# Norm floor on GpSimd, a second matrix by columns, map sums behind the first key logits

### What is the reference?

```python
kh = softmax(kh, axis=-1); qh = softmax(qh, axis=-2) * SCALE
context = einsum('bhdn,bhen->bhde', kh, vh)
out = einsum('bhde,bhdn->bhen', context, qh)
out = einsum('bcn,oc->bon', out, Wo) + bo[None, :, None]
norm = jnp.maximum(jnp.sqrt(jnp.sum(out * out, axis=1, keepdims=True)), 1e-12)
return out / norm * g * np.sqrt(DIM)
...
Z = logits / tau                       # 4 x 4 for each token
for _ in range(50):
    u = -logsumexp(Z + v[..., None, :], axis=-1)
    v = -logsumexp(Z + u[..., :, None], axis=-2)
H_res = exp(Z + u[..., :, None] + v[..., None, :])
...
x_norm = x * rsqrt(mean(x * x, axis=-1, keepdims=True) + RMS_EPS)
H_res_logits = (x_norm @ W_res.T).reshape(B, T, n, n) + H_res_base
```

### What does the change do?

The lower bound of the squared norm is taken by GpSimd, in front of its power, instead of by VectorE. The Sinkhorn matrix is exponentiated twice, the second time with rows and columns exchanged (`skq`), and the column half of an iteration reads that copy. The matrix products that sum the maps' weights, and the constants of VectorE and ScalarE, stand behind the first row of key logits instead of ahead of it.

```diff
-        SK_ACTS = 5 + 3 * -(-(SINKHORN_ITERS - 1) // REFRESH) + 1
+        SK_ACTS = 5 + 4 * -(-(SINKHORN_ITERS - 1) // REFRESH) + 1
...
-            w.wait_ge(s_const, 6)
-            w.wait_ge(s_small[4], 16)
-            for nt in range(NT):
-                t = nc.tensor.matmul(misc[:, 0:MAPS], chain_t[:, 0:P], wmap[:, nt, :], start=nt == 0, stop=nt == NT - 1)
-            t.then_inc(s_wsum, 1)
+            def sum_maps():
+
+                w.wait_ge(s_const, 6)
+                w.wait_ge(s_small[4], 16)
+                for nt in range(NT):
+                    t = nc.tensor.matmul(misc[:, 0:MAPS], chain_t[:, 0:P], wmap[:, nt, :], start=nt == 0, stop=nt == NT - 1)
+                t.then_inc(s_wsum, 1)
...
+                    if b == 0 and r == 0:
+                        sum_maps()
...
+            def constants():
+                w.wait_ge(s_small[0], 16)
+                nc.vector.tensor_scalar(bo_heads[:], bo_heads[:], 1.0 / HEADS, None, ALU.mult).then_inc(s_ready, 1)
+                w.wait_ge(s_small[2], 16)
+                nc.vector.tensor_scalar(g_rows[:], g_rows[:], float(C) ** 0.5, None, ALU.mult).then_inc(s_ready, 1)
+                w.wait_ge(s_sig, 1)
+                nc.vector.tensor_scalar(gates[:, 1:2], gates[:, 1:2], 1.0, None, ALU.add).then_inc(s_ready, 1)
+                w.wait_ge(s_ready, 3)
+                nc.vector.reciprocal(gates[:, 2:3], gates[:, 1:2]).then_inc(s_ready, 1)
+                w.wait_ge(s_ready, 4)
+                nc.vector.tensor_scalar(gates[:, 3:4], gates[:, 2:3], -1.0, 1.0, ALU.mult, ALU.add).then_inc(s_ready, 1)
+                w.wait_ge(s_wsum, 1)
+                nc.vector.tensor_copy(wsum[:], misc[:, 0:MAPS]).then_inc(s_ready, 1)
+                w.wait_ge(s_ready, 6)
+                w.wait_ge(s_small[1], 16)
...
-            def floor_pair(b, p):
-
-                n = b * PAIRS + p
-                w.wait_ge(s_sq, 2 * n + 2)
-                if n >= 2:
-                    w.wait_ge(s_rnorm, n - 1)
-                nc.vector.tensor_scalar(nrm[:, p % 2, 1, :], nrm[:, p % 2, 0, :], NORM_FLOOR * NORM_FLOOR, None,
-                                        ALU.max).then_inc(s_floor, 1)
-
...
-                        step(nc.vector.tensor_tensor(skw, skp, over_i(ska), ALU.mult))
-                        step(nc.vector.tensor_reduce(skr, by_column(skw), AX_X, ALU.add))
+                        if r == 0:
+                            w.wait_ge(s_ska, acts + 1)
+                        step(nc.vector.tensor_tensor(skw, skq, over_j(ska), ALU.mult))
+                        step(nc.vector.tensor_reduce(skr, skw, AX_X, ALU.add))
                         step(nc.vector.reciprocal(skb, skr))
                         yield
...
-                    w.wait_ge(s_ska, acts + 1)
+                    w.wait_ge(s_ska, acts + 2)
                     step(nc.vector.tensor_tensor(sku, sku, skr, ALU.add))
                     yield
-                    w.wait_ge(s_ska, acts + 2)
+                    w.wait_ge(s_ska, acts + 3)
                     step(nc.vector.tensor_tensor(skv, skv, skr, ALU.add))
                     step(nc.vector.tensor_tensor(skw, skz, over_i(sku), ALU.add))
                     step(nc.vector.tensor_tensor(skw, skw, over_j(skv), ALU.add))
                     yield
-                    acts += 3
+                    acts += 4
...
+                    if b == 0 and r == 0:
+                        constants()
...
-                    if i >= 7 and i % 2 and i < NT + 7:
-                        floor_pair(b, (i - 7) // 2)
...
                 function(skp, skw, ACT.Exp, d)
+                function(skq, by_column(skw), ACT.Exp, d)
...
                     function(skp, skw, ACT.Exp, d)
+                    if done < SINKHORN_ITERS:
+                        function(skq, by_column(skw), ACT.Exp, d)
...
-            w.wait_ge(s_small[3], 16)
-            nc.scalar.activation(gates[:, 1:2], gates[:, 0:1], ACT.Exp, scale=-1.0).then_inc(s_sig, 1)
...
+                    if b == 0 and r == 0:
+                        w.wait_ge(s_small[3], 16)
+                        nc.scalar.activation(gates[:, 1:2], gates[:, 0:1], ACT.Exp, scale=-1.0).then_inc(s_sig, 1)
...
-                w.wait_ge(s_floor, n + 1)
+                w.wait_ge(s_sq, 2 * n + 2)
                 if n >= 2:
                     w.wait_ge(s_scl, 2 * (n - 1))
+                nc.gpsimd.tensor_scalar(nrm[:, k, 1, :], nrm[:, k, 0, :], NORM_FLOOR * NORM_FLOOR, None,
+                                        ALU.max).then_inc(s_floor, 1)
+                w.wait_ge(s_floor, n + 1)
                 nc.gpsimd.tensor_tensor(nrm[:, k, 2, :], nrm[:, k, 1, :], half_power[:], ALU.pow).then_inc(s_rnorm, 1)
```

More of the change, by code:

```diff
@@ L379, in xattn_ffn @@
         nmur_all = sb("nmur_all", [P, NB * CT])
-        skz_all, skp_all, skw_all = (sb(n, [P, TMAX, STREAMS, STREAMS]) for n in ("skz", "skp", "skw"))
+        skz_all, skp_all, skq_all, skw_all = (sb(n, [P, TMAX, STREAMS, STREAMS]) for n in ("skz", "skp", "skq", "skw"))
         sku_all, skv_all, ska_all, skb_all, skr_all, bias_all = (
@@ L1006, in sinkhorn @@
                 acts = gr * SK_ACTS
-                skz, skp, skw, sku, skv, ska, skb, skr, bias, soft = (
-                    a[:, 0:T] for a in (skz_all, skp_all, skw_all, sku_all, skv_all, ska_all, skb_all, skr_all, bias_all,
+                skz, skp, skq, skw, sku, skv, ska, skb, skr, bias, soft = (
+                    a[:, 0:T] for a in (skz_all, skp_all, skq_all, skw_all, sku_all, skv_all, ska_all, skb_all, skr_all, bias_all,
                                         soft_all))
@@ L1333, in sinkhorn, with by_column @@
                 T = GROUPS[gr] * CT
-                skp, skw, ska, skb, skr = (a[:, 0:T] for a in (skp_all, skw_all, ska_all, skb_all, skr_all))
+                skp, skq, skw, ska, skb, skr = (a[:, 0:T] for a in (skp_all, skq_all, skw_all, ska_all, skb_all, skr_all))
                 post = coef_all[:, 0:T, STREAMS, :]
+                def by_column(m):
+                    return m.rearrange("p t i j -> p t j i")
                 def function(target, source, func, count):
```

### What does the profiler show before the change?

How to read it: one execution, slowest core, us unless ns; L and a number is a source line. 1 busy time by engine, 2 the same in 40 slices (tenths; PEclk the granted TensorE clock), 3 DMA queues, 4 the chain that set the end, 5 groups by cost and what they waited for, 6 DMA issues and landing times.

```text
span 2598.8 us, 35329 instructions
## 1 busy us (share of the span) xinstructions
PE 2422.8 (93%) x12004; PEld 1920.9 (74%) x12004; DVE 1764.0 (68%) x4242; ACT 1168.1 (45%) x2439; POOL 1068.3 (41%) x979
## 2 busy tenths in 40 slices
PE   7999999999999999999999999999999999999864
PEld 6887878787888787777877778777776776777521
DVE  3554645456877777666766768776688786967787
ACT  3454444445453444446454444535445344443332
POOL 1534536271635345362634527262362442624410
PEclk9999999999999999999999999999999999999877
DMA  7112222313123122225334330323424423331265
GB/s 234 49 66 98 73 91 71 99 40 100 60 67 101 57 98 74 89 72 156 98 122 138 97 125 33 105 75 112 127 65 123 132 84 116 98 117 45 80 184 164
DMA packets 200145, 255.72 MB, mean 98 GB/s; under 512 B 43550, under 2 KB 109854, under 8 KB 199966
## 3 DMA queue, kind: packets, MB, share of 16 engines
q1 hardware_dynamic: 199966, 253.47, 31.1%
HBM read 177.53 MB, written 75.89 MB: 98 GB/s over the span
## 4 chain that ended last, share of the span: by engine, by line
PE 64%; DVE 21%; POOL 6%; issue 6%; ACT 3%; DMA 1%; SPq 0%; DVEq 0%; POOLq 0%; ACTq 0%
PE kc_bank L641 15%; PE big L700 10%; PE tb L742 4%; PE big L615 4%; PE tb L627 4%; PE big L617 3%; PE big L616 3%; PE tb L756 3%; PE big L674 3%; PE big L676 3%; PE big L675 3%; PE tb L685 2%; PE misc L722 2%; DVE stats L883 2%; POOL x_tr L1526 2%
## 5 line engine op out<-in xcount | busy, mean ns | idle before, releaser
L1255 ACT COPY turned<-tb 128x512 f32<-128x512 f32 x512 | 298.7, 587 | 754.4 <-PE tb L685 481.6
L700 PE MATMUL big<-merged,turned 128*128 128x256 f32 x2048 | 494.6, 385 | 32.8 <-ACT turned L1255 26.0
L641 PE MATMUL kc_bank<-ctxt,turned 128*128 128x256 f32 x2048 | 480.7, 381 | 0.0
L700 PEld LDWEIGHTS big<-merged,turned 128*128 128x128 f32 x2048 | 386.2, 191 | 107.9 <-ACT turned L1255 22.5
L641 PEld LDWEIGHTS kc_bank<-ctxt,turned 128*128 128x128 f32 x2048 | 376.0, 191 | 53.4 <-issue 10.8
L1484 POOL TENSOR_TENSOR in_l<-x_sb,in_h 128x512 fp32r<-128x512 f32 x128 | 168.7, 1344 | 589.8 <-ACT in_h L1295 589.8
L1509 POOL TENSOR_TENSOR q_sb<-q_sb,qsum 128x1024 f32<-128x1024 f32 x128 | 243.8, 1905 | 281.6 <-DVE qsum L965 281.5
L674 PE MATMUL big<-wq_h,in_h 128*128 128x512 f32 x512 | 238.3, 465 | 16.9 <-DVE q_sb L953 16.4
L856 DVE TENSOR_REDUCE kmax<-big 128x1 f32<-128x512 f32 x256 | 172.3, 685 | 106.3 <-PE big L617 103.5
L615 PE MATMUL big<-in_h,wk_h 128*128 128x512 f32 x512 | 238.0, 465 | 6.4 <-ACT k_exp L1246 6.1
L756 PE MATMUL tb<-mix_ld,mix_w 121*96 121x512 f32 (+2 forms) x324 | 188.9, 680 | 56.4 <-DVE mix_w L1134 26.3
(11 more groups left out here) (148 smaller groups left out, 4490.0 us busy)
## 6 DMA issues: line engine op xcount, KB each, us to landing
mix_ld<-streams SPq DMA_DIRECT2D x157, 240.0 KB
ctxt<-in_ctx_t SPq DMA_DIRECT2D x64, 512.0 KB, 4.3
x_sb<-in_x SPq DMA_DIRECT2D x64, 512.0 KB, 6.2
x_tr<-in_x_t SPq DMA_DIRECT2D x64, 512.0 KB, 6.7
streams<-x_sb SPq DMA_DIRECT2D x64, 512.0 KB, 3.1
stage<-in_ctx SPq DMA_DIRECT2D x60, 512.0 KB, 4.1
out<-mix_out SPq DMA_DIRECT2D x157, 192.0 KB, 2.2
streams<-y_sb SPq DMA_DIRECT2D x32, 256.0 KB, 2.0
```

The lines of the kernel that those rows point to most:

```text
L641: t = nc.tensor.matmul(kc_bank[:, 0:C], turned[n % 3][:, j * P:(j + 1) * P], ctxt[:, nt, :], start=nt == 0, stop=nt == NT - 1)
L700: t = nc.tensor.matmul(big[2 + p % 2][:, half], turned[n % 3][:, dt * P:(dt + 1) * P], merged[:, dt, :], start=dt == 0, stop=dt == DT - 1)
L1255: nc.scalar.copy(turned[k % 3][:], tb[n % 2][:]).then_inc(s_tba, 1)
```

### What were the times without the change?

| what | before |
|---|---|
| time, median of 3 (lowest to highest) | 2601.37 us (2599.31 to 2602.07) |
| profiled execution: its time, its span | 2600.5 us, 2598.8 us |
| TensorE (PE) busy | 2422.8 us, 93% |
| VectorE (DVE) busy | 1764.0 us, 68% |
| ScalarE (ACT) busy | 1168.1 us, 45% |
| GpSimd (POOL) busy | 1068.3 us, 41% |
| 0 to 37 us: PE, DVE busy | 20.15, 11.44 us |
| 1200 to 1420 us: PE busy, in four stretches | 59.15 of 60, 39.33 of 40, 59.09 of 60, 59.15 of 60 us |
| 2368 to 2453 us (last query stage): PE, DVE busy | 77.75, 67.72 us |
| 2453 to 2561 us (tail): PE, DVE busy | 66.08, 86.54 us |

### What was expected?

The prediction took TensorE to bound the kernel, busy for 2422.8 of 2598.8 us. Its gains of 8 + 9 + 2.2, or 19 us, were rounded to a time of 2581 us, between 2564 and 2592 us.

### Did it help?

New time over old: 0.996, so close to no change.

The changed kernel took 2590.09 us (2587.35 to 2594.3), against 2601.37 us before in the same series: the ratio is 0.996, with a 95% interval of 0.9945 to 0.9974. That is 11.3 us less. The profiled execution was the shortest of the five, 2587.35 us, with a span of 2585.6 us, in which TensorE was busy for 2417.2 us, VectorE for 1715.0, ScalarE for 1172.9 and GpSimd for 1093.3 us.

What follows compares the result with a forecast made beforehand.

Steps and rivals of the forecast that it cites:

- The start: Start of the kernel: key logits begin near 9.85 instead of 21.89 us, second row 6 to 9 us earlier; 8 us gain.
- The floor: Query stages: VectorE freed of the floor's 111.4 us, TensorE's waits for query differences only 16.4 us; 9 us gain overall.
- the term put at nothing: Query stages: GpSimd gets one small instruction more and waits for the squares as for the floor; no cost counted.
- The strongest way to a slower kernel: GpSimd's normalisation some 0.3 us later in each of 128 pairs, TensorE waiting: 38 us, ending at 2620 us; slower 0.03.
- The second matrix: Tail: 49 column reductions 44 ns shorter, 264 to 220 ns, all on the path; 2.2 us gain.

### Why was the prediction right, and where it was wrong?

The time was forecast as 2581 us, in a range of 2564 to 2592 us, and came out at 2590.09 us, near the upper end: 20 us of gain were forecast and 11.3 us measured. (The three terms, 8, 9 and 2.2 us, add up to 19.2 us, which from 2601.37 us gives 2582.2 us.) That the time lies in the range is in part luck: one term had the wrong sign and was 13 us off, and another was too small by 4 us, which hid a part of it.

**What made the kernel faster** is the start, together with the second matrix. With the start alone (the sums of the maps' weights behind the first row of key logits) the kernel took 2593.12 us against 2600.49 us, 7.4 us less; with the second matrix alone (the Sinkhorn matrix also kept by columns) 2594.14 us, 6.4 us less; with the floor under the norm alone moved to GpSimd 2604.82 us, 4.3 us more. The three sum to 9.4 us less, which lies inside the interval of the whole change (6.8 to 14.3 us less).

**The start, forecast at 8 us: right.** TensorE had nothing to do until the maps' weights had landed at 15.07 us, although the first operands of the key logits were ready near 9.85 us. The logits now begin at 10.07 us and the second row at 21.22 instead of 31.14 us. (The prediction took TensorE to be busy without a gap from the first logits on; at 31.14 us it had waited 1.78 us for an exponential, and the change takes that wait away too.) Of these 9.9 us some are given back by a clock at half speed for 6.8 instead of 3.4 us (1.7 us) and a wait of 1.33 us for the context. The rest stays: with the start alone the later batches are 7.0 to 7.2 us earlier up to the twelfth. That an early gain survives 2500 us needed TensorE to be the bound, and it was.

**The floor, forecast at 9 us of gain: this step failed, in sign.** The prediction said that the 111 us which VectorE spent on the floor are VectorE's time and not TensorE's, counted 9 us of gain for them, with no row that gives the nine, and put the small instruction more on GpSimd's list at nothing. With the floor alone moved to GpSimd the kernel lost 4.3 us. With no floor anywhere it took 2585.29 us against 2600.49 us. So taking the floor off VectorE was worth 15.2 us, more than the nine, and what failed is the term put at nothing: the floor on GpSimd cost 19.5 us. It was moved from a place where it is dear to one where it is dearer.

On GpSimd the place in the list was not free. GpSimd does wait for VectorE at other places, but in the stretches that were looked at the floor comes in a run of instructions without a gap, so that 0.3 us stand in front of the power and all behind it. At the end of one query stage this was followed to TensorE: its wait for the scaled rows was 1.25 us instead of 0.97. With the same small instruction put behind the power, where nothing computes with its number, the kernel took 2600.24 us, so some 15.0 of the 19.5 us are GpSimd's time and some 4.6 us the later norm. By which instructions behind it GpSimd's later time reaches TensorE was not followed one by one.

On VectorE most of the 870 ns of a floor was no work: 83 of the 128 floors, 104 of the 111 us, stood until an instruction of GpSimd was done, while the shortest took 103 ns. With the floor gone, a Sinkhorn multiplication of VectorE did the standing: these grew from 173.5 to 237.8 us in all, so 64 of the 111 us came back. How the rest came to be worth 15.2 us is open. Without any floor TensorE's wait for the query differences fell from 16.4 to 11.0 us and that for the maps' blocks from 17.3 to 14.5 us.

The strongest way to a slower kernel that the prediction named, GpSimd's longer list, was thus at work. Its 0.3 us for each pair was right, but not all of 128 pairs passed it on. In the first four batches, where no Sinkhorn step runs, no time was lost from one batch to the next; in the later ones 1.1 us and more, nearly all behind the eleventh of sixteen tiles of the query stage. In all it cost 19.5 us, not 38. It was outweighed in the whole change by the 15.2 us that the floor had cost on VectorE, the start and the second matrix.

**The second matrix, forecast at 2.2 us: the mechanism was right in the tail, the size too small.** The reductions of the tail did go from 264 to 220 ns, 49 times. But the prediction left out those that run between the batches: 147 reductions of twice the size, which went from 381 to 286 ns, 14 us of VectorE's time, and 49 more of the small ones. With the second matrix alone the kernel gained 6.4 us, of which the tail has about 1.7. The rest arose among the batches; how much of it is VectorE being sooner and how much the clock of TensorE in one execution stays open.

**What this leaves.** The changed kernel with no floor took 2575.23 us, 14.9 us less than the changed kernel (13.9 us when each is held against the kernel before in its own series). So the floor on GpSimd is what stood between the measured time and one better than the forecast.

### What carries over to other kernels?

A tiny instruction with a long mean duration is probably waiting for something inside its own duration. Before its time is counted as a gain, look at what runs on the other engine while it stands, and ask which instruction will stand there next: of 111 us, 64 came back in the next one here.

Whether an engine has room for one more instruction is read from its timeline at the place in its list where it goes, not from its share of the span, nor from that of the stage. With the floor on GpSimd, GpSimd was busy for 55 of 93 us around the query stage of the seventh batch and waited 1.1 us or more for VectorE in front of each of its long multiplications there, and yet the instructions behind such a wait, the floor among them, had no gap between them. Time that the engine which sets the bound wins at the very start, by contrast, was kept here: with the start alone 7.2 us were won by the fourth batch, and 7.4 us were there in the measured time.

### What did the runs show of the hardware?

GpSimd's instruction on two numbers per row (128x2) took 211 ns in the median and 0.31 us with the gap behind it; its power on the same numbers took 707 ns. One such instruction more for each of the 128 pairs moved the kernel by 14 to 20 us.

An instruction of VectorE can stand inside its own duration until one of GpSimd ends: one on 128x2 numbers took 103 to 1847 ns, and a multiplication of 128x128 elements 0.28 us in the median alone and 1.67 us behind a GpSimd instruction of 1.90 us.

Up to the last query maximum, TensorE's granted clock fell to half for stretches of 3.4 or 6.8 us in a kernel in which TensorE was busy for over 90% of the time in these stages. In one profiled execution each it stood there for 34.0 us in the changed kernel and 13.6 us in the same kernel without the floor. Over all executions the mean clocks of these two differ by less (0.9788 and 0.9795), so the size of that difference is in part chance. At two places it can be followed: behind waits of 1.25 and 1.27 us the clock fell, and at the same places behind waits of 0.97 and 0.96 us, in the kernel before without its floor, it did not.
